# A third load queue, an earlier product with adjT, and a new order of work at the end of batches 2 and 3

### Which function is being tuned?

```python
def gated(h, adj):                       # three steps, h = x at first
    for _ in range(3):
        a = einsum('nm,bmd->bnd', adj, h)            # taken twice: av = [a, a]
        z = sigmoid(lin(av, w3) + lin(h, u3))
        r = sigmoid(lin(av, w4) + lin(h, u3))
        hv = tanh(lin(av, w5) + lin(r * h, u5))
        h = (1 - z) * h + z * hv
    return h

def attention(x, adj):                   # 8 heads of 32
    q, k, v = x @ Wq + bq, x @ Wk + bk, x @ Wv + bv
    s = q k^T / sqrt(32) + (1 - adj) * -1e9
    return (softmax(s) v) @ Wo + bo

x = layernorm(x + gated(x, adj))         # x: 32 x 256 x 256, float32
x = layernorm(x + attention(x, adj))
```

### Which lines change?

The load of adjT leaves SyncE's queue and is issued by GpSimd as its first instruction, ahead of the identity matrix. On TensorE `a:000` comes between the first two parts of u's product (`u:000`, `ul:000`), and the two `warm` items there are gone, while the 10 ahead of them stay. VectorE makes `lo:u3` ahead of `xT_lo:000`. In attention the copies of turned probabilities of batches 2 and 3 are dealt anew between ScalarE (A) and VectorE (V), and the lists for their end are permuted; of those hunks the end of VectorE's is shown.

```diff
-COPIER = ("AVAVAVAA", "AVAVAVAA", "AVAVAVAV", "AVAVAVVV")
+COPIER = ("AVAVAVAA", "AVAVAVAA", "AAVAAVAV", "VVAVAVAV")
...
-    xt:0 warm:3 u:000 warm:1 ul:000 warm:1 a:000 xt:1 al:000 a:001 al:001 r:000 u:001 rl:000 ul:001 r:001 rl:001 z:000 z:001
+    xt:0 warm:3 u:000 a:000 ul:000 xt:1 al:000 a:001 al:001 r:000 u:001 rl:000 ul:001 r:001 rl:001 z:000 z:001
...
-    make:blank make:power hi:u3 xT_lo:000 lo:u3 x_lo:000 lo:adjT x_lo:001 sum:w4 xT_lo:001 a_lo:000
+    make:blank make:power hi:u3 lo:u3 xT_lo:000 x_lo:000 lo:adjT x_lo:001 sum:w4 xT_lo:001 a_lo:000
...
-    mask2:36 mask:37 mask2:37 copy:35 oT:21 norm2:11 copy:36 rcp:31 copy:37 y2:20 stats2:20 y2:21
-    moments2:20 oT:31 var2:20 stats2:21 moments2:21 norm2:20 y2:30 var2:21 stats2:30 y2:31 moments2:30
-    stats2:31 var2:30 moments2:31 norm2:21 var2:31 norm2:30 norm2:31
+    mask:37 mask2:37 norm2:11 oT:21 copy:35 y2:20 rcp:31 stats2:20 copy:37 moments2:20 y2:21 stats2:21
+    var2:20 moments2:21 var2:21 oT:31 norm2:20 norm2:21 y2:30 stats2:30 y2:31 moments2:30 stats2:31
+    var2:30 moments2:31 var2:31 norm2:30 norm2:31
...
-    load:x0.0 load:adjT load:w4 load:w3 load:bias load:w5 load:u5 load:x1 load:xT1
+    load:x0.0 load:w4 load:w3 load:bias load:w5 load:u5 load:x1 load:xT1
...
         @block.gpsimd
         def _(pool):
+            load_on(pool)("adjT")
             nc.gpsimd.memset(ident[:], 0.0).then_inc(ident_step, 1)
```

More of the change, by code:

```diff
@@ L56 @@
     mix:01 o:00 r:120 o:01 ol:00 ol:01 rl:120 t:111 score:10 z:120 v:120 turn:10 w:120 wl:120 a:121
[L57 to L61, removed]
+    turn:11 al:121 turn:12 u:121 t:120 turn:13 ul:121 r:121 rl:121 mix:10 tri:10 z:121 score:11 x1:20
+    v:121 w:121 wl:121 turn:14 k:20 turn:15 turn:16 t:121 q:20 turn:17 vv:20 tri:11 mix:11 score:20
+    x1:30 o:10 o:11 ol:10 ol:11 q:30 turn:20 k:30 turn:21 vv:30 turn:22 turn:23 score:30 tri:20 mix:20
+    turn:30 score:21 turn:31 turn:32 turn:33 tri:30 turn:24 mix:30 turn:25 score:31 turn:26 turn:27
+    tri:21 mix:21 turn:34 turn:35 o:20 ol:20 turn:36 turn:37 ol:21 tri:31 mix:31 o:30 ol:30 ol:31
 """)
@@ L76 @@
     z_tanh:120 exp2:11 exp:12 exp2:12 cand:120 exp:13 exp2:13 copy:10 a_hi:121 copy:12 r_tanh:121
[L77 to L82, removed]
+    spread:10 rh_hi:121 z_tanh:121 exp:14 exp2:14 x1T_hi:20 exp:15 exp2:15 cand:121 exp:16 exp2:16
+    k_hi:20 exp:17 copy:14 exp2:17 copy:16 q_hi:20 copy:17 oT_hi:10 spread:11 oT_hi:11 x1T_hi:30 exp:20
+    exp2:20 exp:21 exp2:21 q_hi:30 exp:22 exp2:22 k_hi:30 exp:23 exp2:23 copy:20 copy:21 copy:23
+    spread:20 exp:30 exp2:30 exp:31 exp2:31 exp:32 exp2:32 exp:33 exp2:33 exp:24 exp2:24 copy:32 exp:25
+    spread:30 exp2:25 exp:26 exp2:26 exp:27 exp2:27 copy:24 copy:26 exp:34 exp2:34 exp:35 exp2:35
+    spread:21 exp:36 exp2:36 exp:37 exp2:37 copy:34 copy:36 spread:31
 """)
 VECTOR_ORDER = in_order("""
-    make:blank make:power hi:u3 xT_lo:000 lo:u3 x_lo:000 lo:adjT x_lo:001 sum:w4 xT_lo:001 a_lo:000
+    make:blank make:power hi:u3 lo:u3 xT_lo:000 x_lo:000 lo:adjT x_lo:001 sum:w4 xT_lo:001 a_lo:000
     lo:w4 sum:w3 make:bias a_lo:001 lo:w3 sum:w5 xT_full:000 lo:w5 rh:000 x_lo:100 lo:u5 xT_full:001
@@ L99 @@
     mask2:12 mask:13 rh_lo:120 h_lo:111 moments2:01 norm2:00 var2:01 keep:120 mask2:13 m:120 h_new:120
[L100 to L107, removed]
-    mask2:36 mask:37 mask2:37 copy:35 oT:21 norm2:11 copy:36 rcp:31 copy:37 y2:20 stats2:20 y2:21
-    moments2:20 oT:31 var2:20 stats2:21 moments2:21 norm2:20 y2:30 var2:21 stats2:30 y2:31 moments2:30
-    stats2:31 var2:30 moments2:31 norm2:21 var2:31 norm2:30 norm2:31
+    rcp:10 hT_lo:111 copy:11 a_lo:121 y1:120 copy:13 norm2:01 stats1:120 moments1:120 var1:120 rh:121
+    oT:10 norm1:120 rh_lo:121 mask:14 mask2:14 mask:15 mask2:15 mask:16 mask2:16 x1T_lo:20 mask:17
+    mask2:17 keep:121 m:121 h_new:121 copy:15 k_lo:20 y1:121 stats1:121 rcp:11 moments1:121 var1:121
+    q_lo:20 v:20 norm1:121 oT:11 oT_lo:10 mask:20 mask2:20 oT_lo:11 x1T_lo:30 y2:10 mask:21 mask2:21
+    stats2:10 mask:22 mask2:22 y2:11 stats2:11 moments2:10 mask:23 q_lo:30 mask2:23 var2:10 k_lo:30 v:30
+    moments2:11 rcp:20 var2:11 norm2:10 copy:22 mask:30 mask2:30 mask:31 mask2:31 mask:32 oT:20 mask2:32
+    mask:33 copy:30 mask2:33 mask:24 mask2:24 mask:25 rcp:30 copy:31 copy:33 mask2:25 mask:26 mask2:26
+    mask:27 oT:30 mask2:27 copy:25 mask:34 rcp:21 mask2:34 copy:27 mask:35 mask2:35 mask:36 mask2:36
+    mask:37 mask2:37 norm2:11 oT:21 copy:35 y2:20 rcp:31 stats2:20 copy:37 moments2:20 y2:21 stats2:21
+    var2:20 moments2:21 var2:21 oT:31 norm2:20 norm2:21 y2:30 stats2:30 y2:31 moments2:30 stats2:31
+    var2:30 moments2:31 var2:31 norm2:30 norm2:31
 """)
@@ L113 @@
     npow:020 npow:021 fan:00 x1_bo:00 x1_bo:10 fan:01 npow2:00 fan:10 npow2:01 npow:120 fan:11 npow:121
-    fan:20 npow2:10 x1_bo:20 fan:30 npow2:11 fan:21 x1_bo:30 fan:31 npow2:20 npow2:21 npow2:30 npow2:31
+    npow2:10 fan:20 x1_bo:20 fan:30 npow2:11 fan:21 x1_bo:30 fan:31 npow2:20 npow2:21 npow2:30 npow2:31
 """)
 DMA_ORDER = in_order("""
-    load:x0.0 load:adjT load:w4 load:w3 load:bias load:w5 load:u5 load:x1 load:xT1
+    load:x0.0 load:w4 load:w3 load:bias load:w5 load:u5 load:x1 load:xT1
     load:hold load:wk load:wq load:adj load:wv load:wo load:rows load:bv store:00 store:01 store:10
```

### What does the profiler show before the change?

How to read it: one execution, slowest core, us unless ns; L and a number is a source line. 1 busy time by engine, 2 the same in 40 slices (tenths; PEclk the granted TensorE clock), 3 DMA queues, 4 the chain that set the end, 5 groups by cost and what they waited for, 6 DMA issues and landing times.

```text
span 183.6 us, 4243 instructions; the slowest of 8 cores (183.2 to 183.6 us)
## 1 busy us (share of the span) xinstructions
PE 172.8 (94%) x1608; PEld 161.6 (88%) x1608; DVE 141.0 (77%) x382; ACT 114.8 (63%) x307; POOL 16.9 (9%) x30
## 2 busy tenths in 40 slices
PE   7799999999999999999999999999999999788970
PEld 7699999999999999999999899899989989566740
DVE  1497969445648589797885778689989999998993
ACT  3355756346735864349249679769479868899700
POOL 1000000000000001010000600010220200412122
PEclk9999999999999999999999999999999999999997
DMA  6895000841000000000000000000010000000012
GB/s 141 274 277 171 0 0 5 182 132 32 2 0 4 0 0 4 0 0 4 0 0 4 0 2 4 2 4 29 0 32 0 2 4 0 0 5 29 24 36 88
DMA packets 4820, 6.83 MB, mean 37 GB/s; under 512 B 576, under 2 KB 3392, under 8 KB 4800
## 3 DMA queue, kind: packets, MB, share of 16 engines
q1 hardware_dynamic: 4384, 6.04, 11.2%
q10 hardware_dynamic: 416, 0.52, 1.5%
HBM read 5.51 MB, written 1.05 MB: 36 GB/s over the span
## 4 chain that ended last, share of the span: by engine, by line
PE 86%; DMA 4%; DVE 4%; issue 2%; ACT 1%; POOL 1%; POOLq 0%; SPq 0%; DVEq 0%
PE gate_bank L410 64%; PE gate_bank L611 6%; PE gate_bank L636 4%; PE gate_bank L600 4%; DMA stage<-adjT 4%; PE gate_bank L527 3%; PE gate_bank L658 1%; PE gate_bank L545 1%; DVE r_tanh L1009 1%; PE gate_bank L620 1%; POOL rstd L1113 1%; ACT r_tanh L784 1%; DVE move L1023 0%; DVE x L1053 0%; ACT adjT_hi L693 0%
## 5 line engine op out<-in xcount | busy, mean ns | idle before, releaser
L410 PE MATMUL gate_bank<-aT_parts,w_hi 128*128 128x256 f32 x288 | 50.6, 284 | 0.0
L410 PEld LDWEIGHTS gate_bank<-aT_parts,w_hi 128*128 128x128 f32 x288 | 40.7, 189 | 0.6 <-ACT r_tanh L707 0.4
L410 PE MATMUL gate_bank<-aT_parts,w_lo 128*128 128x256 f32 x144 | 28.4, 280 | 0.0
L410 PEld LDWEIGHTS gate_bank<-aT_parts,w_lo 128*128 128x128 f32 x144 | 21.9, 188 | 0.0
L784 ACT ACTIVATE r_tanh<-r_tanh,stat 128x256 f32<-128x256 f32 x32 | 16.1, 505 | 4.9 <-DVE stat L1009 4.7
L707 ACT ACTIVATE r_tanh<-gate_bank,bias_r 128x256 f32<-128x256 f32 x24 | 10.1, 472 | 12.6 <-PE gate_bank L410 12.5
L410 PE MATMUL gate_bank<-rhT_parts,u_hi 128*128 128x256 f32 x96 | 17.4, 283 | 0.0
L784 ACT ACTIVATE z_tanh<-z_tanh,stat 128x256 f32<-128x256 f32 x32 | 15.9, 503 | 0.0
L1009 DVE CUSTOM_DVE_ANT_0 r_tanh<-gate_bank,mask 128x256 f32<-128x256 f32 x32 | 12.4, 417 | 3.7 <-PE gate_bank L600 3.7
L410 PEld LDWEIGHTS gate_bank<-rhT_parts,u_hi 128*128 128x128 f32 x96 | 13.8, 188 | 0.0
L707 ACT ACTIVATE gate_bank<-gate_bank,bias_v 128x256 f32<-128x256 f32 x24 | 9.7, 444 | 6.1 <-PE gate_bank L410 5.8
(11 more groups left out here) (152 smaller groups left out, 452.6 us busy)
## 6 DMA issues: line engine op xcount, KB each, us to landing
out<-x SPq DMA_DIRECT2D x8, 128.0 KB, 2.0
x<-x SPq DMA_DIRECT2D x3, 256.0 KB, 9.6
spare_a<-w4T SPq DMA_DIRECT2D x1, 512.0 KB, 7.4
spare_b<-w3T SPq DMA_DIRECT2D x1, 512.0 KB, 8.7
spare_a<-w5T SPq DMA_DIRECT2D x1, 512.0 KB, 9.5
hT<-xT SPq DMA_DIRECT2D x2, 256.0 KB, 9.5
spare_b<-u3T ACTq DMA_DIRECT2D x1, 256.0 KB, 2.6
x<-x ACTq DMA_DIRECT2D x1, 256.0 KB, 7.3
```

The source lines that it names most:

```text
L410: last = nc.tensor.matmul(psum, left_at(left[l], c), right_at(right[r], c), start=(start and n == 0), stop=(stop and n == wanted[-1]), ski ...
```

### How long did it take before?

| | |
|---|---|
| time, median of 3 runs | 186.04 us (185.97 to 186.6) |
| the profiled execution's own time | 185.38 us |
| its span, slowest core | 183.6 us (all cores 183.2 to 183.6) |
| TensorE matmul busy | 172.8 us (94%) |
| VectorE busy | 141.0 us (77%) |
| ScalarE busy | 114.8 us (63%) |
| GpSimd busy | 16.9 us (9%) |
| chain that ended last | PE 86%, DMA 4%, DVE 4%, issue 2% |
| of it, the transfer of adjT | 4% |
| transfer of adjT, issue to landing | 6.9 us |
| transfer of x0.1 on ScalarE's queue | 7.3 us |

### Did it help?

The kernel now needs 1.2% more time.

The changed kernel took 189.17 us (median of 6 runs, 186.65 to 189.81), against 186.24 us for the kernel before in the same rounds. The ratio is 1.0122, 95% interval 1.0085 to 1.0158: slower by some 2.3 us (0.0122 of 186.24). The two medians by themselves lie 2.9 us apart, at the upper end of that interval. Executions in which the cores of one die ran at a clearly lower granted clock, or which lay over 1.5% above the fastest of their kernel, are left out of every ratio (here the one of 189.81 us).

The account below looks back on a forecast made before the run. The prediction took adjT's transfer to bound the start, and VectorE and ScalarE the end. It summed 186.04 - 1.2 (start) - 0.3 (end) = 184.5 us, with 8 chances in 10 for 183.5 to 186.1.

Parts of the forecast that it names:

- The bytes stay, so three first loads share the rate: Kernel start: three first loads of 256 KB share 254 GB/s; u3 and x0.0 land perhaps half a microsecond later.
- a gain of 1.2 us: Kernel start: 1.2 us won, not 2, since the rest of u's product comes behind and x0.1 shares the rate.
- adjT lands near 6 instead of 8.3, its product starts near 7: Kernel start: on its own queue adjT lands near 6 us, its product starts three quarters of a microsecond later.
- Of the gain some is lost, as the rest of u's product (ul:000) comes behind: TensorE at the start: about 1.4 us of matmuls now follow adjT's product, so the gain is not 2 us.
- The two fillers are worth nothing: TensorE at the start: the two removed fillers stood in waits, so dropping them is worth nothing.
- All that is won at 9 us reaches the end: TensorE is all but full until about 156 us, so time won at 9.13 us should reach the end.
- The end wins 0.3 us: Kernel end: one 0.69 us copy leaves VectorE for ScalarE, batch 2 work moves ahead of the last copy; 0.3 us won.
- The other side: Start and end: slow GpSimd issue, late identity, TensorE waiting for adjT, end losing 0.5 us; 187.0 us; chance of slower 0.10.

Follow-up runs that it names:

- SyncE's place filled: Changed kernel plus a second transfer of adjT, 256 KB that nobody reads, between x0.0 and w4 on SyncE's queue; 187.75 us, ratio 1.0086.

### Why was the prediction wrong?

**The cause of the loss.** adjT went to a third queue, GpSimd's, and x0.1, the input of the pair's second batch, which waits on ScalarE's queue and is needed by the very next matmuls, landed 9.5 to 11.9 us after issue instead of 6.4 to 7.9. TensorE stood still for it, 3.03 us on the slowest core, and then ran its next 3.40 us there at a clock of 0.51. With the queue move alone the kernel took 1.0118 of the time before; with x0.1 put ahead of w4 on SyncE's queue, and the rest of the change left in, it took 0.9966, against 1.0122 for the change.

**The bytes stay, so three first loads share the rate.** This was the step of the forecast that failed. The total rate did stay (249 GB/s on the slowest core while it waited, and the forecast had 254), and the loads ahead were hardly touched: x0.0 landed 3.95 us after issue instead of 3.85, by the median of the cores, where half a microsecond was forecast. The one that paid was the fourth, x0.1. The forecast named it as sharing the rate, but gave its delay no term and took it to come in time for a gain of 1.2 us; it came 3.4 us later. From 4 to 6 us adjT got 0.22 MB and x0.1 0.04 on core 0, where x0.1 had got 0.22 before. From 6 to 8 us the queues of SyncE and ScalarE moved 124 and 117 packets, and 0.48 and 0.12 MB: the counts were near equal, the bytes were not. The Trainium skill, "DMA: Bandwidth & Descriptors", section "Queues, rings and completion order", says that each DMA engine takes its queues in turn, a packet at a time. The near-equal counts from 6 to 8 us agree with it, whatever a packet of the trace is beside one of that page; the counts from 4 to 6 us (141 of SyncE's queue, 57 of GpSimd's, 41 of ScalarE's) and from 8 to 10 us (205 and 107) are not equal, so that the share goes by packets is shown for one stretch only.

**adjT lands near 6 instead of 8.3, its product starts near 7.** It did not. ScalarE began to split adjT at 7.22 to 8.61 over the cores, before at 7.46 to 8.35. GpSimd issued at 1.23, only 0.2 us sooner than SyncE had, and the transfer took 6.0 to 7.3 us against 6.0 to 6.9. Only with x0.1 on SyncE's queue did the split begin at 6.11 to 7.78.

**Of the gain some is lost, as the rest of u's product (ul:000) comes behind.** The direction was right, and it took all the gain. With adjT's load put back and the new order kept, the kernel was 0.85% (1.6 us) slower than with the new end alone. The rest of u's product had been free work inside the wait; behind the wait it costs its time: on core 0 the second turn of x started 1.49 us after the product with adjT instead of 0.55. That is a loss of 0.9 us, and the median of all core spans was 0.9 us up as well. The rest of the 1.6 us was seen on the slowest cores, which in nine of ten runs showed a lowered mean clock. Even where adjT and x0.1 both came early, the second turn of x started at 9.14 instead of 9.37 on core 0: the whole start was worth 0.23 us there. The first turn of h, which ends the first gated step of one batch, moved from a median of 28.78 to 28.66, and the kernel was no faster (0.9966) than with the new end alone (0.9937).

**The two fillers are worth nothing.** Not isolated. With the load back and the new order, one core fell to a mean clock of 0.65 between 9.1 and 14 us after an idle time of 1.81 us; before, all cores showed 1.00 there. That the fillers are gone does not bring the low clock by itself: with x0.1 ahead they are gone too, and none of 80 cores showed a mean clock under 0.99. Nor do they prevent it: with the queue move alone they stayed, and 7 of 24 cores did. Whether the fillers, or the rest of u's product in the wait, had kept the clock up before stays open.

**All that is won at 9 us reaches the end.** This held nearly, for losses: a mark at 28 us (the first turn of h) that came 1.76 or 5.34 us later moved the span by 0.6 and 4.1. Most of the difference is the new end. From the mark to the end the cores took a median of 154.5 us before and 153.55 with the new end alone, but also 154.2 with the queue move alone, where the end is the old one. So 1.0 us of the 1.2 is the new end, and some 0.3 us of a late start comes back without it.

**The end wins 0.3 us.** The direction was right and the term too small: with the new end alone the kernel took 185.18 us, 1.2 us under before. Between 156 and 165 us VectorE worked 8.77 instead of 8.30 us on core 0, and TensorE 7.72 instead of 6.94. I had priced the one copy that changes its engine, not the waits between engines: TensorE's longest wait after 130 us, 1.3 us for a copy by VectorE, was gone, and none was longer than 0.5 us. Which of the moved items is worth how much was not tried.

**The other side.** The forecast gave its strongest way to a slower kernel, 187.0 us, by three steps: GpSimd issues slowly and the identity is late, TensorE waits for adjT ahead of the rest of u's product, and the end loses. Only the second was there, as told above. GpSimd's issue took 0.71 us and the identity was ready at 2.70 instead of 1.48, still well ahead of x0.0, and the end won. The side was right, but the main cause, the late x0.1, was not in it.

The parts add up only roughly. Queue alone times end alone is 1.0118 x 0.9937 = 1.0055, the change is 1.0122 (1.0085 to 1.0158); the queue's interval of 0.0065 either way leaves room for the rest. How much the new order costs on top of a late x0.1 is therefore open: the first turn of h was no later with it (31.06) than without (31.27).

### What carries over to other kernels?

Before a load gets a queue of its own, list what else is in flight and what needs it next: here the load on the new queue took the transfer time that another load had had, and that one, with packets of 1 KB beside packets of 3.9 KB, landed 3.4 us later. In the Trainium skill, "DMA: Bandwidth & Descriptors", section "Rules for kernel authors", spreading transfers over SyncE, ScalarE and GpSimd is said to give no bandwidth; that agrees with adjT here, which took 6.0 to 7.3 us on its own queue and 6.0 to 6.9 before. The place in the order is what mattered (x0.1 ahead of w4 took 2.9 us off the changed kernel), though here it only made good the loss. Work that fills a wait is free only while it stands ahead of the wait, and an order should not pull the waiting item in front of it.

### What did the runs show of the hardware?

- Two moves of loads together did more than the sum of each: a third queue with SyncE's place filled delayed x0.1 by 1.15 us, SyncE's 512 KB loads brought forward without a third queue by 0.5 us (within the spread of the cores), and both by 3.4 us.
- The delay differed between the 8 cores of one execution by 2.4 us (landing after 9.5 to 11.9 us) though all run one program, so the slowest core pays more than the median: spans of 183.6 to 187.3 us in the profiled execution, where before they lay within 0.4 us. Over five executions of the changed kernel the spans lay 1.4 to 3.7 us apart, and over 32 of the kernel before, beside the experiments, 0.5 to 2.9 us.
- After 0.99 us of work in 4.00 us the granted clock was 0.51 of full speed (the 1.2 GHz level) for the next 3.40 us, and four matmuls with adjT took 1.20 us instead of the 0.72 that they take at full clock. On another core, after 1.75 us of work in the same 4.00 us, it stayed at 1.00.
